# Dense-tap positions through DRAM, and corner sums finished by identity products

**Profile.** One profiled execution on the slowest core, in us unless ns is written; L12 is line 12 of the kernel. 1 busy time (PEld: TensorE's weight loads), 2 busy tenths in 40 slices (PEclk: granted clock), 3 DMA queues, 4 the chain that ended last, 5 costly groups with the idle time before them and its releaser, 6 DMA issues. The chain is left out here.

```text
span 240.0 us, 2575 instructions
## 1 busy us (share of the span) xinstructions
PE 190.2 (79%) x894; PEld 104.7 (44%) x894; DVE 169.0 (70%) x276; ACT 112.0 (47%) x163; POOL 101.0 (42%) x111
## 2 busy tenths in 40 slices
PE   8998998866876878877977989386889878799920
PEld 7363958653322233333963668252233323243600
DVE  1996614599579889998375425997798999921272
ACT  2121304474885877641104422859559765124222
POOL 5000007787777777300000037777777775000010
PEclk9999997555799799999999995589599999999965
DMA  7500022323333333200000203323323333000004
GB/s 244 214 0 3 0 87 66 111 90 102 100 106 102 94 103 104 80 0 1 3 0 0 87 24 110 102 94 109 104 96 110 104 100 103 0 0 3 0 0 175
DMA packets 7887, 17.60 MB, mean 73 GB/s; under 512 B 1729, under 2 KB 3906, under 8 KB 7746
## 3 DMA queue, kind: packets, MB, share of 16 engines
q0 software_dynamic: 4608, 12.59, 16.8%
q1 hardware_dynamic: 3122, 4.32, 5.1%
q10 hardware_dynamic: 144, 0.52, 0.5%
HBM read 15.33 MB, written 2.10 MB: 73 GB/s over the span
## 5 line engine op out<-in xcount | busy, mean ns | idle before, releaser
L349 POOL DMA_INDIRECT G<-table,idx x96 | 95.0, 989 | 53.8 <-issue 42.9
L752 ACT ACTIVATE ps<-pos_y,second 128x1024 f32<-128x1024 f32 x48 | 52.7, 1113 | 13.8 <-DVE S L559 5.9
L336 POOL TENSOR_TENSOR rstd<-var,half_neg 128x1 f32<-128x1 f32 (+1 forms) x4 | 2.6, 638 | 76.5 <-DVE var L399 47.7
L572 DVE TENSOR_TENSOR GW<-G,ps 128x1024 f32<-128x1024 f32 (+1 forms) x32 | 30.3, 947 | 0.1
L559 DVE SCALAR_TENSOR_TENSOR x<-ps,hat_x 128x1024 f32<-128x1024 f32 x24 | 29.2, 1216 | 0.9 <-ACT ps L752 0.9
L983 PE MATMUL ps<-first,GS 128*128 128x128 f32 x48 | 12.9, 325 | 19.4 <-DVE GS L587 19.3
L824 PE MATMUL ps<-first 128*128 128x128 f32 x180 | 27.1, 305 | 0.0
L925 PE MATMUL ps<-om_split,sel 128*128 128x512 f32 x30 | 16.7, 597 | 12.5 <-ACT pos_y L732 4.7
L824 PEld LDWEIGHTS ps<-first 128*128 128x128 f32 x180 | 24.5, 214 | 4.0 <-issue 3.8
L939 PE MATMUL ps<-x,V 128*64 128x512 f32 x96 | 26.2, 624 | 0.0
L779 ACT ACTIVATE sT<-ps 128x256 f32<-128x256 f32 (+1 forms) x32 | 10.3, 321 | 24.2 <-PE ps L983 24.1
(11 more groups left out here) (135 smaller groups left out, 252.6 us busy)
## 6 DMA issues: line engine op xcount, KB each, us to landing
G<-table,idx POOLq DMA_INDIRECT x96, 2.7
second<-in_second SPq DMA_DIRECT2D x1, 1432.5 KB, 8.1
table<-feat_t SPq DMA_DIRECT2D x4, 256.0 KB, 2.2
out<-x SPq DMA_DIRECT2D x4, 256.0 KB, 2.2
x<-in_x ACTq DMA_DIRECT2D x1, 512.0 KB, 4.4
x<-in_x SPq DMA_DIRECT2D x1, 512.0 KB, 5.1
first<-in_first SPq DMA_DIRECT2D x1, 224.0 KB, 4.2
at_w<-in_w_b SPq DMA_DIRECT2D x1, 1.0 KB
```

Source lines behind the costliest of these rows:

```text
L349: pool.indirect_dma_start(out=G[:, done % RING, k, :], out_offset=None, in_=table[b], in_offset=bass.IndirectOffsetOnAxis(ap=idx[b][:, n:n ...
L572: dve.tensor_tensor(GW[:, :, k0:k1].rearrange("p c k e -> p k c e"), G[:, (b * TILES + t) % RING, k0:k1].rearrange("p k (c e) -> p k c e", ...
L752: act.activation(near(cd), pos_y[:, (b * DENSE + i) % 2], ACT.Abs, bias=fld["own"][:, 1 + t:2 + t]).then_inc(s_ny, 1)
```

**Starting point.**

| | us |
|---|---|
| median of 3 runs | 242.6 (241.63 to 242.97) |
| the profiled execution | 241.81 |
| its span in the trace | 240.0 |
| busy: PE / DVE / ACT / POOL | 190.2 / 169.0 / 112.0 / 101.0 |
| gathers of stage 0, first start to last start | 36.56 to 97.96 |
| gathers of stage 1, first start to last start | 141.13 to 201.42 |
| DVE's first `GW` of stage 0 / stage 1 | 48.97 / 152.17 |

**Computes.**

```python
out = jax.nn.relu(group_norm(conv(x, w1), ...))          # 64 channels
om = conv(out, w_off, pad=1) + b_off                     # 27 rows: x, y offsets and a mask for 9 taps
mask = jax.nn.sigmoid(om[:, 2 * K:])
py = grid_y[None] + off_y
px = grid_x[None] + off_x
sampled = bilinear_sample(out, py, px) * mask[:, None]   # 4 corners with weights wy * wx
out = jnp.einsum('bckhw,ock->bohw', sampled, w2.reshape(w2.shape[0], w2.shape[1], K))
```

**Change tried.**

1. Positions of the dense taps: PE sorts the nine rows out of `om_sb` with one product for each half (`to_rows`, bank 0), ACT copies them to `places_r` and their sigmoid to `masks_r`, SP writes them to a DRAM table `row_table` and, when this has landed, reads each row back into all 128 partitions (`hat_x`, `pos_y`, `mod_x`): 9 transfers in stage 0 and 6 in stage 1, 512 KB written in SBUF by each. `om_split`, `sel` and all `positions` products are gone; `hat_x` is finished in place by two activations.
2. Corner sums: unit 2t keeps its first addition on DVE (`GA`), unit 2t+1 has none. The remaining sums are made by PE, as products with the identity that accumulate in PSUM: 2 pairs x 2 terms in unit 2t, 1 pair x 4 terms in unit 2t+1. `GS` is gone. The two kinds of unit have banks of their own (`B_ST = [1, 2]`).
3. V is projected within `features` (four products in place of `keep_clock`, four after the offset convolution), and its copies out of PSUM move ahead on DVE. `VS` comes from eight accumulating products of 192 columns, and the two reductions on DVE are gone.

The diff, cut to its core (small declarations and the old forms of `weigh`, the positions and their preparation are left out):

```diff
                 sp.dma_start(table_rows(table[b], 1), table_source(1)).then_inc(s_tab[b], 16)
+                sp.wait_ge(s_rows, b + 1)
+                for h in range(2):
+                    sp.dma_start(half(row_table[b][0:2 * DENSE], h),
+                                 places_r[h * HID:h * HID + 2 * DENSE]).then_inc(s_rowd[b], 16)
+                if b == 0:
+                    sp.wait_ge(s_masks, 1)
+                    for h in range(2):
+                        first_row = h * HID + SLOT
+                        sp.dma_start(half(row_table[b][2 * DENSE:], h),
+                                     masks_r[first_row:first_row + DENSE]).then_inc(s_rowd[b], 16)
+                sp.wait_ge(s_rowd[b], 64 if b == 0 else 32)
+                for i in range(DENSE):
+                    for axis, dst in enumerate((hat_x[:, i], pos_y[:, i], mod_x[i])[:3 - b]):
+                        r = axis * DENSE + i
+                        sp.dma_start(dst, row_table[b][r:r + 1].to_broadcast([P, N])
...
+            def weigh(b, n):
+                dve.wait_ge(s_V, 4 * b + n + 1)
+                if n < 2:
+                    src, dst = ps[:, B_V[n], :], V[:, n * TILES // 2:(n + 1) * TILES // 2].rearrange("p t d e -> p (t d e)")
+                if n == 2:
+                    src, dst = ps[:, B_V2, :], V2[:].rearrange("p t e -> p (t e)")
+                if n == 3:
+                    src, dst = ps[:, B_VS, 0:DENSE * HID], VS[:].rearrange("p d e -> p (d e)")
+                dve.tensor_scalar(dst, src, 1.0 if n == 3 else -1.0, None, ALU.mult).then_inc(s_weigh, 1)
...
+                weigh(b, 0)
...
-                    dve.wait_ge(s_omhi, 2 * b + h + 1)
-                    dve.tensor_tensor(half(om_split[2 * SLOT:], h), half(om_sb, h),
-                                      half(om_split[0:2 * SLOT], h).bitcast(F32),
-                                      ALU.subtract).then_inc(s_omlo, 1)
...
-                weigh(b)
+                weigh(b, 2)
+                weigh(b, 3)
...
                     dve.wait_ge(s_gather[b][t][part], 16 * (k1 - k0))
-                    if done >= 2:
-                        dve.wait_ge(s_gs, done - 1)
+                    tile = b * TILES + t
+                    if part == 0 and tile:
+                        dve.wait_ge(s_ga, tile)
+                    if part and done >= 4:
+                        dve.wait_ge(s_st, done - 3)
...
-                        G[:, (b * TILES + t) % RING, k0:k1].rearrange("p k (c e) -> p k c e", e=HID),
+                        (GW1[:, t % 2] if part else GW0[:]).rearrange("p c k e -> p k c e"),
+                        G[:, tile % RING, k0:k1].rearrange("p k (c e) -> p k c e", e=HID),
...
                         product(chunks.pop(0))
-                    dve.wait_ge(s_gw, done + 1)
-                    dve.tensor_tensor(GA[:, :, k0:k1], GW[:, 0:2, k0:k1], GW[:, 2:4, k0:k1],
-                                      ALU.add).then_inc(s_ga, 1)
+                    if part == 0:
+                        dve.wait_ge(s_gw, done + 1)
+                        if done >= 4:
+                            dve.wait_ge(s_st, done - 3)
+                        dve.tensor_tensor(GA[:, t % 2], GW0[:, 0:2], GW0[:, 2:4], ALU.add).then_inc(s_ga, 1)
                     for c in chunks:
                         product(c)
-                    dve.wait_ge(s_ga, done + 1)
-                    if done >= 4:
-                        dve.wait_ge(s_st, done - 3)
-                    dve.tensor_tensor(GS[:, t % 2, k0:k1], GA[:, 0, k0:k1], GA[:, 1, k0:k1],
-                                      ALU.add).then_inc(s_gs, 1)
 
...
                                    ACT.Copy).then_inc(s_omA, 1)
-                for h in range(2):
-                    act.wait_ge(s_omA, 2 * b + h + 1)
-                    act.activation(half(om_split[0:2 * SLOT], h), half(om_sb, h),
-                                   ACT.Copy).then_inc(s_omhi, 1)
+                act.wait_ge(s_rowm, 2 * b + 2)
+                act.activation(places_r[:], ps[:, B_ROWS, :], ACT.Copy).then_inc(s_rows, 1)
+                if b == 0:
...
+                act.wait_ge(s_spread[b][i][0], 16)
+                act.activation(hat_x[:, i], hat_x[:, i], ACT.Abs, bias=fld["own"][:, 0:1]).then_inc(s_nx, 1)
+                act.wait_ge(s_nx, b * DENSE + i + 1)
+                act.activation(hat_x[:, i], hat_x[:, i], ACT.Relu, scale=-1.0, bias=1.0).then_inc(s_hx, 1)
...
@@ -848,7 +808,15 @@
                           mv[0:p, 0:m, :].rearrange("p m s -> p (m s)"),
                           start=True, stop=True).then_inc(s_gm, 1)
 
-            def features(b):
+            def project(b, dense_weights, n):
+                if n == 1:
+                    pe.wait_ge(s_ftA, b + 1)
+                for t in range(4 * n, 4 * n + 4):
+                    mm = pe.matmul(ps[:, B_V[n], t % 4 * P:(t % 4 + 1) * P], feat[:, t * P:(t + 1) * P],
+                                   dense_weights[0:HID, 0:2 * HID], start=True, stop=True)
+                mm.then_inc(s_V, 1)
...
-                keep_clock(7, IDLE[10 + b])
+                project(b, dense_weights, 0)
...
+                def to_rows(h):
+                    pe.wait_ge(s_omA, 2 * b + h + 1)
+                    pe.matmul(ps[h * HID:(h + 1) * HID, B_ROWS, :], fld["rows"][0:2 * SLOT], half(om_sb, h),
+                              start=True, stop=True).then_inc(s_rowm, 1)
...
+                pe.wait_ge(s_ftD, b + 1)
+                to_rows(0)
+                project(b, dense_weights, 1)
+                to_rows(1)
                 to_pixels(1)
...
+                for t in range(TILES):
+                    mm = pe.matmul(ps[:, B_VS, 0:DENSE * HID], feat[:, t * P:(t + 1) * P], dense_weights[0:HID],
+                                   start=(t == 0), stop=(t == TILES - 1))
+                mm.then_inc(s_V, 1)
...
-                    pe.wait_ge(s_gs, done + 1)
-                    if done >= 1:
-                        pe.wait_ge(s_sT, done)
-                    for q in pairs(u):
-                        mm = pe.transpose(ps[:, B_ST, q * P:(q + 1) * P],
-                                          GS[:, t % 2, 2 * q:2 * q + 2, :].rearrange("p k e -> p (k e)"), ident)
+                    if part:
+                        pe.wait_ge(s_gw, done + 1)
+                    else:
+                        pe.wait_ge(s_ga, b * TILES + t + 1)
+                    if done >= 2:
+                        pe.wait_ge(s_sT, done - 1)
+                    for n, q in enumerate(pairs(u)):
+                        terms = [GW1[:, t % 2, c] for c in range(CORNERS)] if part else \
+                                [GA[:, t % 2, a, 2 * q:2 * q + 2] for a in range(2)]
+                        for j, term in enumerate(terms):
+                            mm = pe.matmul(ps[:, B_ST[part], n * P:(n + 1) * P],
+                                           term.rearrange("p k e -> p (k e)"), ident,
+                                           start=(j == 0), stop=(j == len(terms) - 1))
                     mm.then_inc(s_st, 1)
                     if sum(BESIDE[:u + 1]) == 0:
                         keep_clock(0, IDLE[8 + u])
-                    positions(u)
```

More of the change, by code:

```diff
@@ L747, in chunk @@
                 if t == 0:
-                    for h in range(2):
-                        act.wait_ge(s_free[h], fill(b, i, 1) + 1)
+                    act.wait_ge(s_spread[b][i][1], 16)
+                if c == 0:
+                    act.wait_ge(s_weigh, 4 * b + 4)
                 if cd >= NRING:
                     act.wait_ge(s_S, cd - NRING + 1)
-                act.activation(near(cd), pos_y[:, (b * DENSE + i) % 2], ACT.Abs,
+                act.activation(near(cd), pos_y[:, i], ACT.Abs,
                                bias=fld["own"][:, 1 + t:2 + t]).then_inc(s_ny, 1)
@@ L1098, in constants @@
     own[:, 1:] = -(p // W)[:, None] - ROWS * np.arange(TILES)
-    sel = np.zeros((P, DENSE, 3), np.float32)
+    rows = np.zeros((P, HID), np.float32)
     for i in range(DENSE):
-        for axis in range(3):
-            sel[np.arange(4) * SLOT + axis * TAPS + GTAPS + i, i, axis] = 1
+        for axis, column in enumerate((i, DENSE + i, SLOT + i)):
+            rows[np.arange(2) * SLOT + axis * TAPS + GTAPS + i, column] = 1
     pick = np.zeros((P, PICK), np.float32)
@@ L1112, in constants @@
             "g8": np.kron(np.eye(P // 8), np.full((8, 8), 1 / 8)).astype(np.float32),
-            "own": own, "sel": sel, "pick": pick, "ramp": ramp}
+            "own": own, "rows": rows, "pick": pick, "ramp": ramp}
 def pack(fields, parts):
```

160 lines of the change are left out of this document (39 added, 121 removed).

**After the run.** Run time went down by 4.2%.

The changed kernel takes 231.94 us (median of 4 runs, 231.84 to 232.07), beside 242.12 us for the kernel before in the same set (241.25 to 242.97). The ratio is 0.958, 95% interval 0.9541 to 0.962. The profiled run took 231.88 us, its span is 230.1 us; the span before was 240.0 us. The forecast was 231.8 us.

The account below looks back on a forecast made before the run. DVE was taken to bound both stages, with the gathers' floor behind it. Gains of 5.5 us in stage 0 and 5.3 in stage 1, together 10.8, take the profiled 241.8 to 231.0, plus 0.8 for the median: 231.8 us, range 225 to 240.

Parts of the forecast that it names:

- DVE sets both ends before: At tile 7 DVE runs behind the gathers, 11.2 us late in stage 0 and 5.2 in stage 1.
- Part 1, DVE's relief: Corner sums leaving DVE save 0.86 us a tile, making it 6.87; 6.0 us saved before tile 7 starts.
- PE's price of it: Identity products cost PE 0.26 us each, 2.05 a tile; its whole four-chunk tile takes 6.3 to 6.8 us.
- The stalls: Of 7.2 us idle ahead of `mask` in both stages, 1 us recovered in each, bounds 0 to 4.
- The ends of the stages: From tile 7 to the last contraction, 0.5 us shorter in each stage; PE at its limit costs 1 us in each.
- Part 2, the start: DVE's first unit starts at 46.7 to 51.2 us in stage 0, 151.3 to 155.8 in stage 1; taken 0 and +1.2.
- Part 3, the broadcasts: Positions by DMA at 2.4 us a transfer; stage 0's first mask lands at 52.6, one us late.
- the forecast's own signs of being wrong: DVE waiting long for PE inside tiles, ACT for a landing in each `prepare_x`, or gathers landing clearly later than 2.7 us.
- PE as the wall: Rival: PE full in the tiles, six us more of low clock in each stage, late starts; 240.4 us, chance 0.17.
- Everything clear: Rival: full clock at both starts and all stalls gone, both stages at the gathers' floor; 225.2 us, chance 0.08.
- Slow broadcast: Rival: reading one 4 KB row 128 times takes 7 us a transfer, delaying both stages; 249.6 us, chance 0.09.
- An identity product as four transposes: Rival: each identity product costs 0.88 us, PE 11.3 us a tile; about 295 us, a chance in a hundred.

Follow-up runs that it names:

- dve_sums: The changed kernel with all corner sums back on DVE; 239.68 us, ratio 0.9867 to the kernel before.
- tail_sums_dve: The changed kernel with all sums of the last tile of each stage on DVE, and no other; 227.43 us, ratio 0.9397 to the kernel before.
- after_again: The changed kernel run once more, unchanged, in a later set; 232.63 us, ratio 0.9576 to the kernel before.
- vs_one: The changed kernel with one of the eight products that fill `VS`, so its output is not the reference's; 230.96 us, ratio 0.9546 to the kernel before.
- spread_twice6: The changed kernel with six broadcasts of each stage sent twice, the extra one first into an unread tile; 240.26 us, ratio 0.9887 to the kernel before.
- pe_sums_alone: The kernel before with only the corner sums moved to PE, selector products and single bank kept; 245.62 us, ratio 1.0116 to the kernel before.
- late_sums_again: late_sums_dve run once more, unchanged; 227.0 us, ratio 0.9352 to the kernel before.
- late_sums_dve: The changed kernel with the last tile's sums, and first two-tap additions in stage 1's tiles 4 to 6, on DVE; 227.28 us, ratio 0.9401 to before.

**Why the prediction was right, point by point.**

**DVE sets both ends before: right.** With a lighter DVE and PE able to follow, DVE came up to the gathers at tile 7 of both stages.

**Part 1, DVE's relief: right.** 0.86 us a tile and 6.87 for the tile were forecast and are measured. Stage 0's tiles went from 55.31 in dve_sums to 49.81, 5.5 us for the 6.0; stage 1's from 52.06 to 47.61, 4.5 us, cut short by the gathers' floor.

**PE's price of it: right in a tile, short at the ends.** Four products with the identity take 202.50 - 201.42 = 1.08, 0.27 each, for 0.26. PE's whole tile was put at 6.3 to 6.8 us. It is 6.9 on average: the `GA` units of stage 1 start at 156.40 and, six tiles on, at 197.81, 6.90 a tile, with no idle time between. The doubt that came from the Trainium skill ("TensorE: Matmul & The Clock Gate", Terms: "4× faster for FP32" for the transpose mode) falls with the rows: 0.33 for one lone transpose and 0.44 for two, beside 1.08 for four products; nowhere a factor of four.

**The stalls: the term that was mis-sized.** One us in each stage was taken as recovered, bounds 0 to 4. dve_sums, which has the same sums on DVE as before, recovers 5.1 and 2.6, in stage 0 more than the upper bound. That is as much as the whole 7.2 us ahead of `mask` in both stages, of which the forecast took 2. In after that group's idle time is down to 2.9 us:

```profile
L550 DVE SCALAR_TENSOR_TENSOR mask<-ps,hat_x 128x1024 f32<-128x1024 f32 x12 | 14.6, 1215 | 2.9 <-ACT ps L712 2.9
```

But `mask` was only one of the forms that waited. From the first `GW` to tile 7's, DVE's waits in the kernel before come to 5.9 us in stage 0, all in tiles 1 to 4 and none in tile 5, which the forecast read, and to 4.2 us in stage 1. In dve_sums they are 0 and 0.6.

**The ends of the stages: the term on the other side.** For stage 0 a tail shorter by 0.5 and a cost of 1 us for PE at its limit were forecast, and for stage 1 the same. The tails are longer by 2.1 and 2.5. In the last tile the products stand where PE has no more cover, and the text had counted that cost as 0.4 us. tail_sums_dve shows it in stage 0, where 1.5 us of tail come back with those products alone (1.3 against after_again). In stage 1 it is 2.7 us against after and 1.4 against after_again, but tile 7 starts later behind the first gather there.

So stage 0 gained 8.7 us (114.48 to 105.79) where 5.5 were forecast, and stage 1, from its first gather, 3.2 (75.09 to 71.94) where 5.3 were. The sum of both, 11.8, is near the 10.8 forecast; what is left, 0.5 between the stages and 1.5 in the last part, had no term. That the total is right to 0.1 us is luck, twice. Errors of 3.2, -2.1 and about -2 leave 9.9 us for the 10.8 forecast, so the profiled execution took 231.88 us where 231.0 were forecast. And the median was put 0.8 us above the profiled execution, as it stood before; after's lies 0.06 above it.

**Part 2, the start: right.** First `GW` at 48.81 (forecast 46.7 to 51.2, taken 48.97) and +1.4 us in stage 1 (forecast +1.2, though the middle of its own 151.3 to 155.8 is 1.4 behind 152.17). `V2` took 1.97 us at the full clock in stage 0 (2.1 to 3.5 forecast), and `VS` took 5.38 and 5.43 us at 1.2 GHz (3.1 to 6.2):

```profile
40.61 1.97 PE L878 MATMUL ps<-second,feat 64*128 64x64 f32 x16
42.43 5.38 PE L882 MATMUL ps<-second,feat 64*128 64x192 f32 x16
```

vs_one puts their price at some 1 us, not 4: gathers and mask are due right behind. The opening's copy was worth nothing, as said: first gather 36.72 for 36.56.

**Part 3, the broadcasts: right in the main.** Rows in DRAM and the first issue at 43.4 as forecast, the mask at 51.8 for 52.6, half a us late for one. The rate in after, over the window in which they run:

```profile
50.00:54.00 4.00, 3.10 (x14) 3.13 (x15) 3.42 (x5) 2.65 (x4) 3.30 (x3) 0.50 1.03 393
```

393 GB/s with the gathers' 105 taken off gives 1.8 us a transfer, and so do the landings: the first of the nine at 48.0, the last at 62.6. 2.4 was taken. (The low end for stage 1's first chunk should read 147.1 + 2 + 3.2 + 1.1 = 153.4, not 153.9.) "The remaining transfers have 10 us and more" is true of tap 2 and of tap 1's mask. Tap 1's `hat_x` in stage 0 landed at 53.3 and ACT took it up at 56.96, 3.7 us later. spread_twice6 shows how little more would have been too much. One of the forecast's own signs of being wrong came true for a while: gathers issued from 44 to 52 us landed after 6.3 us in the median, for 2.6 before, and those of 138 to 146 after 6.8, for 2.9 before. DVE's waits for them in tiles 0 to 6 are 1.00 us in all, at 151.11, so the forecast stood even so.

**The rivals.** PE as the wall (240.4 us): its signs are there, PE full and DVE waiting 7.5 us for it at the end, but without the lower clock in mid-stage that would have made it costly. pe_sums_alone, at 245.6 us, is near this rival, though hand-overs stand behind it as well as the clock. Everything clear (225.2): refuted, though tail_sums_dve, at 227.43, comes to within some 2 us of it. Slow broadcast: wrong by its price. An identity product as four transposes: excluded.

**The last part** was not in the forecast. In after the clock falls within the four last products of the kernel:

```profile
214.46 5.16 PE L1044 MATMUL ps<-th,at_w 17*128 17x512 f32 x8
```

They took 3.69 us before and in late_sums_again, where it fell behind them. This is 1.5 us. PE was booked as busy in all of the time from 160 us to this fall at 216.5, so the forecast's "gaps are what comes before a fall" doesn't hold for this one; why the clock falls here rather than later isn't settled. The code alone doesn't fix the place: in the two profiles of late_sums_dve's code it is some 3 us apart (in 214 to 215 and in 217 to 218), and the last products take 4.01 and 3.69 us.

**What to carry to other kernels.**

Moving work from the slowest engine to the next one pays inside a pipeline and costs at its end: count the last tile apart, and leave the work where it was there, if the relieved engine stands idle at that point. Before sums are handed to an engine, look at its hand-overs and not only at its busy share: here moving the sums was worth some -2.9% beside the rest of the change (0.9867 to 0.958), which takes the hand-overs away, and +1.2% without it. Where a change takes away the partner of a hand-over, price the stall by the whole of the idle time booked there, as the upper case at least.

**What the runs showed of the hardware.**

- One 4 KB row of DRAM read by all 128 partitions goes at the rate of other large loads: 390 GB/s for all DMA together, 1.8 us for 512 KB, beside 440 GB/s in the opening. In exchange gathers beside it land late: 6.3 us in the median for those issued from 44 to 52 us, and 7.4 at most, for 2.7 and 3.8 before. DVE waited 1.00 us for one at 151.11.
- Eight products of 64 rows by 192 columns take 5.4 us at 1.2 GHz, 0.67 each, and the DVE's small copy waits 4.5 us for them.
- The clock was at 1.2 GHz at the starts of both stages in every kernel here, with or without idle products in the first two units; PE has gaps of 3 us there, ahead of the first `GA` (3.09 in stage 0, 2.91 in stage 1 of after). With PE fed without gaps from 160 us on, the fall in the middle of stage 1 that before had did not come; at 216.5 us the clock fell even so.
